# A local transformer stage on one core: another order on each engine, and a copy that changes engine

## The chip, the cores and the metric

The kernel runs on one core of a Trainium2 chip. A core has five engines with instruction streams of their own: TensorE (matrix multiplication, in the profile PE, its weight loads PEld), VectorE (DVE), ScalarE (ACT), GpSimd (POOL) and SyncE (SP), which issues the DMAs here. They meet at semaphores. TensorE writes to PSUM, eight banks of 128 partitions by 512 fp32; the rest lies in SBUF. The metric is the device time of one execution in microseconds (us).

## The reference, cut to what matters

The reference has four layers; each normalises its input, computes one mixing block and one gated block, and adds their product. The change lies in the gated block of the first layer, a local transformer of depth 6 on 16 sequences of 256 tokens with 128 channels:

```
for i in range(6):
    x = attn_layer(shift_tokens(x), Wqkv[i], q_scale[i], k_scale[i], Wo[i]) + x
    x = ffn_layer(shift_tokens(x), ln_g[i], ln_b[i], W1[i], b1[i], W2[i], b2[i]) + x
```

attn_layer projects to 16 heads of 64, divides queries and keys by their lengths, rotates them, scores each window of 32 tokens against itself and the window before, takes a masked softmax, mixes and projects out. ffn_layer is a normalisation, a GELU gate over 341 hidden columns and a projection. shift_tokens moves half of the channels one token on.

## The kernel before, in words

The stage is `local_transformer_stage`. All data is fp32. A tile is 128 tokens; a layer has 32 tiles, so there are 192 (TILES). The stage is a software pipeline over steps n, written out by hand as one loop on each engine: in step n tile n is projected, tile n-2 is transposed and scored, tile n-3 has its probabilities normalised, transposed and mixed, and tile n-4 is projected out. Every four tiles form a group, whose feed-forward part runs in steps at fixed lags: `measure_rows` at lag 9, `turn_rows` and `normalise_rows_of` at 11, `hidden` and its GELU at 12, `project_hidden` and `store_group` at 13. So steps come in four kinds, by the remainder of n by four: 0 has the hidden work, 1 measures rows and ends with the projection of the hidden group, 2 has nothing extra, 3 turns rows. Steps of odd n also turn x for the next sequence (`turn_x`).

TensorE's list of a plain step is: `project` Q0, turn of query half 0 (`turn_qk`, four transposes), `project` Q1, turn of query half 1, `project_out` of heads 0 to 3, turn of key half 0, heads 4 to 7, turn of key half 1, `project` K0, turn of probability half 0 (`turn_probs`), mask and first half of the scores, `project` K1, turn of probability half 1, second half of the scores, heads 8 and 9, first half of the mixture (`mix`), heads 10 to 15, second half of the mixture. In fp32 one product is two matrix instructions in the trace, so a part of four heads shows as x8 and a projection as x2.

The banks set the waits. All transposes go into one bank (`turn_bank`): the next may start when the copy of the one before has ended (`wait_turn_bank`). Projections, gates, values and the group's output take turns on two banks (`ring`): each waits until its predecessor but one has been read (`wait_ring`). Two banks hold scores, two the mixture, one the output rows. A mixture half goes from its two banks to SBUF by two copies, for both halves on ScalarE (`copy_mixed`); the output of a tile is added to its rows by `store` on VectorE, a step later. ScalarE has two tables: natural logarithm with exponential, and GELU; `gelu` loads the second before the first of three chunks and the first again after the third. The matrix shapes are whole-array (128 by 128) for projections, turns, outputs and hidden work, 64 rows by 32 columns for mask and scores, 64 rows by 128 columns for the mixture.

VectorE's order in a step is `sum_probs`, `store`, row normalisation, `rotate` Q0 and Q1, gate products, row measures, `rotate` K0, `shift_scores` (two maxima, two subtractions), `rotate` K1, `store_group`. GpSimd adds, clamps, refines the root and multiplies by it.

Of the kernel before, what the change touches and what calls it, by code (L numbers as in the profile page):

```python
# [885 lines left out]
def local_transformer_stage(core):  # L886
# [11 lines left out]
    with ExitStack() as ctx:  # L898
        def sb(name, shape, dt=F32):
# [6 lines left out]
                 "rec_ready", "p_ready", "u_done", "u_copied", "y_done", "stored", "v_copied", "m_done", "m_copied",  # L906
# [60 lines left out]
        for n in range(LAST_STEP):  # L967
# [4 lines left out]
            if group_at(n, 11) is not None:  # L972
                add_turn(("g", group_at(n, 11)), "cols_ready", group_at(n, 11) + 1)
# [3 lines left out]
            if n % 2 == 1 and n + 1 < TILES:  # L977
                add_turn(("x", (n + 1) // 2), "x_cols", n + 3)
            if n < TILES:
                for unit in (Q0, Q1):  # L980
                    add_ring(("p", n, unit), "rotated", UNITS * n + unit + 1)
# [34 lines left out]
        with nc.Block() as block:  # L1016
# [93 lines left out]
            def _(pe):  # L1110
# [61 lines left out]
                def mix(i, piece):  # L1172
# [4 lines left out]
                    if piece == 1 or i >= 1:  # L1177
                        pe.wait_ge(sem["u_copied"], 4 * i + 2 * piece)
# [8 lines left out]
                def project_out(i, heads):  # L1187
                    if heads.start == 0:
                        pe.wait_ge(sem["u_copied"], 4 * (i + 1))
# [4 lines left out]
                    for h in heads:  # L1194
                        last = nc.tensor.matmul(y_bank[:, 0:P], u[:, i % 2, h // 2, h % 2, :], m[:, h, :], start=(h == 0),  # L1195
                                                stop=(h == HEADS - 1))
                    if heads.stop == HEADS:
                        last.then_inc(sem["y_done"], 1)
# [49 lines left out]
                for n in range(LAST_STEP):  # L1248
                    now = lambda lag: 0 <= n - lag < TILES
                    if now(0):  # L1250
                        project(n, Q0)
                    if now(2):
                        turn_qk(n - 2, "q", 0)
                    if now(0):
                        project(n, Q1)
                    if now(2):
                        turn_qk(n - 2, "q", 1)
                    if now(4):
                        project_out(n - 4, range(0, 4))
                    if group_at(n, 12) is not None:  # L1260
                        hidden(group_at(n, 12), 0)
                    if now(2):
                        turn_qk(n - 2, "k", 0)
                    if now(4):
                        project_out(n - 4, range(4, 8))
                    if group_at(n, 12) is not None:
                        hidden(group_at(n, 12), 1)
# [15 lines left out]
                    if now(2):  # L1283
                        scores(n - 2, range(4, 8))
                    if now(4):
                        project_out(n - 4, range(8, 10))
                    if group_at(n, 11) is not None:
                        turn_rows(group_at(n, 11))
# [3 lines left out]
                    if now(3):  # L1292
                        mix(n - 3, 0)
# [12 lines left out]
            def _(act):  # L1306
# [43 lines left out]
                def copy_mixed(i, piece):  # L1350
                    act.wait_ge(sem["u_done"], 2 * i + piece + 1)
                    if i >= 2 and piece == 0:
                        act.wait_ge(sem["y_done"], i - 1)
                    for h in range(2):
                        to = u[:, i % 2, :, h, 64 * piece:64 * piece + 64].rearrange("p j (w q) -> p w j q", w=2)
# [24 lines left out]
                def gelu(q, c):  # L1380
                    n, k = INS[c], CH * q + c
                    if c == 0:
                        nc.scalar.preload_act_table_set("gelu_and_others")
# [11 lines left out]
                for n in range(LAST_STEP):  # L1395
                    now = lambda lag: 0 <= n - lag < TILES
                    if now(0):
                        square(n, Q0)
                    if now(2):
                        copy_turned("q", n - 2, 0)  # L1400
                    if n - 1 in root_number:
                        take_root(n - 1)
                    if now(0):
                        square(n, Q1)
                    if now(2):
                        copy_turned("q", n - 2, 1)
                    if group_at(n, 12) is not None:
                        gelu(group_at(n, 12), 0)
                    if now(2):
                        copy_turned("k", n - 2, 0)  # L1410
                    if group_at(n, 12) is not None:
# [1578 lines left out]
```

## Time and profile before

| | |
|---|---|
| Median of 3 runs | 5393.07 us (5383.29 to 5398.34) |
| The profiled execution's own time | 5392.81 us |
| Its span | 5391.0 us |
| Mean granted clock of TensorE | 0.934 of full speed |
| TensorE busy | 4720.6 us (88%) |
| VectorE busy | 3708.4 us (69%) |
| ScalarE busy | 2807.9 us (52%) |
| GpSimd busy | 2810.1 us (52%) |

The span is from the first to the last recorded instruction. An engine is busy while an instruction of its own runs; ends of matrix instructions are modelled, so that the time from one start to the next says more than a duration. The local transformer's projections run from 220 us to 3485 us.

### The profile page before, as it was taken

The numbers are of one execution on the slowest core, as the hardware profiler recorded it, in microseconds if no ns is written. First come the engines' busy times: TensorE is split into PE (matmuls) and PEld (weight loads), VectorE is DVE, ScalarE is ACT, GpSimd is POOL, SyncE is SP. The second block draws the span as 40 slices with busy tenths as digits, with TensorE's granted clock in tenths as the row PEclk, the third lists the DMA queues.
The fourth block names the chain that finished last, engine by engine and source line by source line (L and its number), as shares of the span: only waits on it lengthen the run. The fifth ranks groups of instructions, "written<-read, shape, count | busy, mean of one in ns | idle before, by whom it ended". The sixth has DMA issues, their size and how long they took to land. (4 is left out here: it accounts for less than half of the span.)

```text
span 5391.0 us, 143191 instructions
## 1 busy us (share of the span) xinstructions
PE 4720.6 (88%) x57069; PEld 3338.6 (62%) x57103; DVE 3708.4 (69%) x8589; ACT 2807.9 (52%) x6208; POOL 2810.1 (52%) x3349
## 2 busy tenths in 40 slices
PE   7699999999999999999999999955375999845886
PEld 3367676666667767666676667744363667623665
DVE  7677777777777777777777777746725656577443
ACT  2266666666666666666666666621023666641342
POOL 4477776777677767776777777701122333311000
PEclk9799999999999999999999999977587999967898
DMA  0211111111111111111111110000211000010012
GB/s 21 66 35 25 25 35 37 25 25 33 32 29 25 35 31 29 25 35 33 29 25 34 22 28 21 18 24 2 77 52 24 2 2 2 1 25 13 26 29 58
DMA packets 312165, 150.62 MB, mean 28 GB/s; under 512 B 146143, under 2 KB 301004, under 8 KB 311244
## 3 DMA queue, kind: packets, MB, share of 16 engines
q1 hardware_dynamic: 309451, 137.20, 10.5%
q8 instruction: 461, 7.55, 0.6%
q0 software_dynamic: 2048, 4.20, 0.3%
q14 instruction: 205, 1.67, 0.1%
HBM read 101.10 MB, written 27.41 MB: 24 GB/s over the span
## 5 line engine op out<-in xcount | busy, mean ns | idle before, releaser
L1450 POOL TENSOR_TENSOR loc_a<-loc_a,loc_b 128x512 f32<-128x512 f32 x768 | 977.2, 1272 | 598.3 <-DVE loc_b L1526 598.3
L1127 PE MATMUL psum<-loc_wqk,loc_xt 128*128 128x512 f32 x1536 | 837.6, 628 | 12.3 <-DVE loc_b L1526 5.9
L1195 PE MATMUL psum<-loc_m,xn_rows 128*128 128x128 f32 x6144 | 843.7, 280 | 3.8 <-DVE y_rows L1558 2.6
L1475 POOL TENSOR_TENSOR loc_a<-loc_a,loc_rn 128x512 f32<-128x512 f32 x768 | 784.9, 1043 | 0.1
L1195 PEld LDWEIGHTS psum<-loc_m,xn_rows 128*128 128x128 f32 x6144 | 745.6, 192 | 55.9 <-issue 36.0
L1319 ACT ACTIVATE loc_sq<-psum 128x512 f32<-128x512 f32 x768 | 456.1, 594 | 449.6 <-PE psum L1127 443.2
L1522 DVE TENSOR_TENSOR loc_a<-psum,loc_rope 128x512 f32<-128x512 f32 x768 | 523.9, 682 | 174.9 <-ACT loc_sq L1319 161.7
L1356 ACT COPY xn_rows<-psum 128x512 f32<-128x512 f32 x768 | 412.3, 589 | 326.6 <-PE psum L1183 324.3
L1482 POOL TENSOR_TENSOR xn_cols<-xn_cols,loc_rec 128x512 f32<-128x512 f32 x384 | 392.3, 1042 | 307.5 <-DVE loc_rec L1553 307.5
L1135 PEld LDWEIGHTS psum<-ident,loc_a 128*128 128x128 f32 x3072 | 347.7, 142 | 317.9 <-issue 307.1
L1526 DVE TENSOR_TENSOR loc_b<-psum,loc_rope 128x512 f32<-128x512 f32 x768 | 520.8, 678 | 0.0
L1530 DVE TENSOR_REDUCE loc_n<-loc_sq 128x8 f32<-128x512 f32 x768 | 517.1, 673 | 0.0
L1135 PE MATMUL psum<-ident,loc_a 128*128 128x128 f32 x3072 | 477.0, 278 | 10.4 <-ACT loc_qt L1337 7.2
L769 POOL TENSOR_TENSOR l2a_p<-l2a_p,l2a_rec 128x256 f32<-128x256 f32 (+1 forms) x256 | 211.5, 826 | 441.5 <-DVE l2a_rec L756 441.5
L1183 PE MATMUL psum<-xn_cols,loc_x 64*128 64x256 f32 x3072 | 435.6, 402 | 1.1 <-ACT xn_rows L1356 0.9
L1537 DVE TENSOR_REDUCE loc_top<-psum 128x8 f32<-128x512 f32 x384 | 247.3, 686 | 236.7 <-PE psum L1158 236.7
L1337 ACT COPY loc_kt<-psum 128x512 f32<-128x512 f32 x384 | 224.7, 585 | 306.2 <-PE psum L1135 306.2
L1158 PE MATMUL psum<-loc_kt,loc_qt 64*32 64x64 f32 x24576 | 333.8, 223 | 3.2 <-issue 2.5
L1158 PEld LDWEIGHTS psum<-loc_kt,loc_qt 64*32 64x32 f32 x24576 | 295.0, 105 | 50.8 <-issue 39.6
L1168 PEld LDWEIGHTS psum<-ident,xn_cols 128*128 128x128 f32 x1536 | 181.2, 141 | 225.1 <-issue 225.1
L1127 PEld LDWEIGHTS psum<-loc_wqk,loc_xt 128*128 128x128 f32 x1536 | 232.7, 191 | 122.2 <-issue 59.7
L1183 PEld LDWEIGHTS psum<-xn_cols,loc_x 64*128 64x128 f32 x3072 | 264.4, 186 | 67.2 <-issue 10.4
(370 smaller groups left out, 8532.2 us busy)
## 6 DMA issues: line engine op xcount, KB each, us to landing
loc_x<-loc_shifted SPq DMA_DIRECT2D x192, 256.0 KB, 4.0
loc_shifted<-y_rows SPq DMA_DIRECT2D x144, 64.0 KB
loc_wqk<-in_L_ffn_Wqkv SPq DMA_DIRECT2D x24, 256.0 KB, 3.8
x_rows<-y_rows SPq DMA_DIRECT2D x96, 64.0 KB
x_rows<-y_rows SPq DMA_DIRECT2D x96, 63.5 KB
moe_w<-in_L_ffn_W SPq DMA_DIRECT2D x16, 256.0 KB, 5.0
l3a_qk<-l3a_rot SPq DMA_DIRECT2D x16, 256.0 KB, 2.1
grp_w<-in_L_ffn_W SPq DMA_DIRECT2D x16, 256.0 KB, 4.2
```

Of the source, the lines that this page charges most:

```text
L1127: nc.tensor.matmul(ring("p", i, unit), xt[:, b % 2, t * P:(t + 1) * P], wqk[:, unit * 512:(unit + 1) * 512], start=True, stop=True).then_i ...
L1135: last = nc.tensor.transpose(turn_bank[:, j * P:(j + 1) * P], a[:, (UNITS * i + unit) % (3 * UNITS), j * P:(j + 1) * P], core.ident[:, :])
L1158: last = nc.tensor.matmul(score_bank[h][32 * w:32 * w + 32, 64 * j:64 * j + 64], qt[rows_h, i % 2, j, 32 * w:32 * w + 32], kt[rows_h, b % ...
L1183: last = nc.tensor.matmul(u_bank[h][:, 256 * v:256 * v + 256], x2[rows_h, b % 3, WPT * t + w, :], pt[rows_h, i % 2, :, 32 * w:32 * w + 32] ...
L1195: last = nc.tensor.matmul(y_bank[:, 0:P], u[:, i % 2, h // 2, h % 2, :], m[:, h, :], start=(h == 0), stop=(h == HEADS - 1))
L1319: nc.scalar.activation(sq[:, g % 2, :], ring("p", i, unit), ACT.Square).then_inc(sem["squared"], 1)
L1356: nc.scalar.copy(to, u_bank[h].rearrange("p (w j q) -> p w j q", w=2, j=PAIRS)).then_inc(sem["u_copied"], 1)
L1450: nc.gpsimd.tensor_tensor(part, part, b_[:, g % 2, :], ALU.add).then_inc(sem["added"], 1)
L1475: nc.gpsimd.tensor_tensor(part, part, rn[:, i % 2, 8 * unit:8 * unit + 8].rearrange("p (h e) -> p h e", e=1).to_broadcast([P, 8, DH]), ALU ...
L1522: nc.vector.tensor_tensor(a[:, g % (3 * UNITS), :].rearrange("p (h d) -> p h d", d=DH), src.rearrange("p (h d) -> p h d", d=DH), cos, ALU. ...
L1526: nc.vector.tensor_tensor(b_[:, g % 2, :].rearrange("p (h s d) -> p h s d", s=2, d=32), halves, sin, ALU.mult).then_inc(sem["rotated"], 1)
L1530: nc.vector.tensor_reduce(n2[:, i % 2, 8 * unit:8 * unit + 8], sq[:, g % 2, :].rearrange("p (h d) -> p h d", d=DH), AX.X, ALU.add).then_in ...
```

## The change

TensorE: both query projections stand first; the output is projected in four parts of four heads, three between turns and one before the second mixture; the hidden work is in one piece behind the second key turn; both halves of the scores stand behind the second probability turn, with the first mixture between them; rows are turned behind x. ScalarE: the root is taken before the first query turn is copied; the GELU table is loaded before the second query turn is copied, and the three GELUs stand behind the copies of the keys; `copy_mixed` copies the first half only; rows are copied behind x. VectorE: a new `keep_mixed` copies the second half (semaphore `u_kept`); keys are rotated ahead of the maxima; `store` takes tile n-4, behind them; rows are normalised behind the query rotations. GpSimd: the root is refined ahead of the probabilities' normalisation.

```diff
@@ TensorE
                     if now(0):
                         project(n, Q0)
+                        project(n, Q1)
                     if now(2):
                         turn_qk(n - 2, "q", 0)
-                    if now(0):
-                        project(n, Q1)
+                    if now(4):
+                        project_out(n - 4, 0)
                     if now(2):
                         turn_qk(n - 2, "q", 1)
                     if now(4):
-                        project_out(n - 4, range(0, 4))
-                    if group_at(n, 12) is not None:
-                        hidden(group_at(n, 12), 0)
+                        project_out(n - 4, 1)
...
                     if now(2):
                         turn_qk(n - 2, "k", 1)
                     if group_at(n, 12) is not None:
-                        hidden(group_at(n, 12), 2)
+                        for c in range(CH):
+                            hidden(group_at(n, 12), c)
                     if now(0):
                         project(n, K0)
                     if now(3):
                         turn_probs(n - 3, 0)
-                    if now(2):
-                        mask_scores(n - 2)
-                        scores(n - 2, range(0, 4))
                     if now(0):
                         project(n, K1)
                     if now(3):
                         turn_probs(n - 3, 1)
                     if now(2):
+                        mask_scores(n - 2)
+                        scores(n - 2, range(0, 4))
+                    if now(3):
+                        mix(n - 3, 0)
+                    if now(2):
                         scores(n - 2, range(4, 8))
...
                     if now(4):
-                        project_out(n - 4, range(10, 16))
+                        project_out(n - 4, 3)
+                    if group_at(n, 11) is not None:
+                        turn_rows(group_at(n, 11))
@@ ScalarE
                     if now(0):
                         square(n, Q0)
+                    if n - 1 in root_number:
+                        take_root(n - 1)
                     if now(2):
                         copy_turned("q", n - 2, 0)
-                    if n - 1 in root_number:
-                        take_root(n - 1)
                     if now(0):
                         square(n, Q1)
+                    if group_at(n, 12) is not None:
+                        nc.scalar.preload_act_table_set("gelu_and_others")
                     if now(2):
                         copy_turned("q", n - 2, 1)
...
                         copy_turned("k", n - 2, 1)
                     if group_at(n, 12) is not None:
-                        gelu(group_at(n, 12), 2)
+                        for c in range(CH):
+                            gelu(group_at(n, 12), c)
...
-                    if now(3):
-                        copy_mixed(n - 3, 1)
@@ GpSimd
                     if n - 1 in root_number:
                         clamp(n - 1)
+                        refine_root(n - 1)
@@ VectorE
+                def keep_mixed(i):
+                    dve.wait_ge(sem["u_done"], 2 * i + 2)
+                    if i >= 2:
+                        dve.wait_ge(sem["y_done"], i - 1)
+                    for h in range(2):
+                        to = u[:, i % 2, :, h, 64:128].rearrange("p j (w q) -> p w j q", w=2)
+                        nc.vector.tensor_copy(to, u_bank[h].rearrange("p (w j q) -> p w j q", w=2, j=PAIRS)).then_inc(sem["u_kept"], 1)
...
                     if now(3):
                         sum_probs(n - 3)
-                    if now(5):
-                        store(n - 5)
-                    if group_at(n, 11) is not None:
-                        normalise_rows_of(group_at(n, 11))
                     if now(0):
                         rotate(n, Q0)
                         rotate(n, Q1)
+                    if group_at(n, 11) is not None:
+                        normalise_rows_of(group_at(n, 11))
...
                     if now(0):
                         rotate(n, K0)
+                        rotate(n, K1)
                     if now(2):
                         shift_scores(n - 2)
-                    if now(0):
-                        rotate(n, K1)
+                    if now(4):
+                        store(n - 4)
+                    if now(3):
+                        keep_mixed(n - 3)
```

The first output part of a tile now waits for both `u_copied` and `u_kept`, the first mixture for `u_kept` of the tile before, the second mixture for the two ScalarE copies of the first.

## Rows read from the trace of the kernel before

**Rows 1.** Busy time by engine, 500 us of the stage; then clock, DMA share, GB/s.
```profile
1000.00:1500.00 500.00, 495.81 (x6640) 349.47 (x6640) 385.67 (x709) 312.41 (x602) 358.34 (x438) 1.00 0.13 31
```

**Rows 2.** Timeline, TensorE, step of remainder 2: start, duration, line, operation, count.
```profile
1952.69 1.02 PE L1127 MATMUL psum<-loc_wqk,loc_xt 128*128 128x512 f32 x2
1953.55 0.60 PE L1135 MATMUL psum<-ident,loc_a 128*128 128x128 f32 x4
1953.99 1.02 PE L1127 MATMUL psum<-loc_wqk,loc_xt 128*128 128x512 f32 x2
1954.97 0.63 PE L1135 MATMUL psum<-ident,loc_a 128*128 128x128 f32 x4
1956.38 0.61 PE L1135 MATMUL psum<-ident,loc_a 128*128 128x128 f32 x4
1959.15 0.63 PE L1168 MATMUL psum<-ident,xn_cols 128*128 128x128 f32 x4
1959.71 0.41 PE L1145 MATMUL psum<-loc_window_mask,loc_pick 64*32 64x512 bf16 x8
1960.71 1.12 PE L1127 MATMUL psum<-loc_wqk,loc_xt 128*128 128x512 f32 x2
1961.67 0.60 PE L1168 MATMUL psum<-ident,xn_cols 128*128 128x128 f32 x4
1962.20 0.86 PE L1158 MATMUL psum<-loc_kt,loc_qt 64*32 64x64 f32 x64
1964.70 1.60 PE L1195 MATMUL psum<-loc_m,xn_rows 128*128 128x128 f32 x12
1966.23 1.13 PE L1183 MATMUL psum<-xn_cols,loc_x 64*128 64x256 f32 x8
1967.30 1.12 PE L1127 MATMUL psum<-loc_wqk,loc_xt 128*128 128x512 f32 x2
```

**Rows 3.** Timeline, VectorE and ScalarE, the same step.
```profile
1952.89 0.69 DVE L1598 TENSOR_TENSOR y_rows<-psum,y_rows 128x512 f32<-128x512 f32 x1 [3.08 <-PE psum L1242]
1954.24 0.58 ACT L1337 COPY loc_qt<-psum 128x512 f32<-128x512 f32 x1
1954.71 0.25 ACT L1342 ACTIVATE loc_log<-loc_n 128x36 f32<-128x36 f32 x1
1963.10 1.29 DVE L1537 TENSOR_REDUCE loc_top<-psum 128x8 f32<-128x512 f32 x2 [1.31 <-PE psum L1158]
```

**Rows 4.** Timeline, TensorE and ScalarE, a step of remainder 0 (hidden work).
```profile
1982.65 1.13 PE L1127 MATMUL psum<-loc_wqk,loc_xt 128*128 128x512 f32 x2
1986.37 1.28 ACT L1383 ACT_TABLE_LOAD   x1
1987.67 0.69 ACT L1387 ACTIVATE x_rows<-psum,loc_b 128x512 f32<-128x512 f32 x1
1989.94 1.88 PE L1233 MATMUL psum<-x_rows,loc_w 128*128 128x512 f32 x4
1991.00 0.69 ACT L1387 ACTIVATE x_rows<-psum,loc_b 128x512 f32<-128x512 f32 x1 [1.17 <-PE psum L1233]
1993.15 0.68 ACT L1387 ACTIVATE x_rows<-psum,loc_b 85x512 f32<-85x512 f32 x1 [0.27 <-PE psum L1233]
1993.89 1.12 PE L1127 MATMUL psum<-loc_wqk,loc_xt 128*128 128x512 f32 x2
2002.97 1.13 PE L1127 MATMUL psum<-loc_wqk,loc_xt 128*128 128x512 f32 x2
```

**Rows 5.** Groups by line, whole span: count, busy us, mean ns, idle before, releaser.
```profile
L1319 ACT ACTIVATE loc_sq<-psum 128x512 f32<-128x512 f32 x768 | 456.1, 594 | 449.6 <-PE psum L1127 443.2 <-DVE loc_n L1530 5.9
L1591 DVE SCALAR_TENSOR_TENSOR x_rows<-psum,loc_b,x_rows 128x512 f32<-128x512 f32 x144 | 107.9, 750 | 213.7 <-PE psum L1233 209.9 <-ACT x_rows L1387 3.9
L790 DVE COPY l2a_ot<-psum 128x512 f32<-128x512 f32 x64 | 43.6, 681 | 5.6 <-PE psum L709 5.6
L1558 DVE TENSOR_TENSOR y_rows<-psum,y_rows 128x128 f32<-128x128 f32 x192 | 44.0, 229 | 14.1 <-PE psum L1195 13.8
```

More of the change, by code:

```diff
@@ L1185, in mix, with project_out @@
                     last.then_inc(sem["u_done"], 1)
-                def project_out(i, heads):
-                    if heads.start == 0:
-                        pe.wait_ge(sem["u_copied"], 4 * (i + 1))
+                def project_out(i, part):
+                    if part == 0:
+                        pe.wait_ge(sem["u_copied"], 2 * (i + 1))
+                        pe.wait_ge(sem["u_kept"], 2 * (i + 1))
                         if i % NT == 0:
@@ L1193, in project_out @@
                             pe.wait_ge(sem["stored"], i)
-                    for h in heads:
+                    for h in range(4 * part, 4 * part + 4):
                         last = nc.tensor.matmul(y_bank[:, 0:P], u[:, i % 2, h // 2, h % 2, :], m[:, h, :], start=(h == 0),
                                                 stop=(h == HEADS - 1))
-                    if heads.stop == HEADS:
+                    if part == 3:
                         last.then_inc(sem["y_done"], 1)
@@ L1264, in _ @@
                     if now(4):
-                        project_out(n - 4, range(4, 8))
-                    if group_at(n, 12) is not None:
-                        hidden(group_at(n, 12), 1)
+                        project_out(n - 4, 2)
                     if now(2):
@@ L1283, in _ @@
                     if now(2):
+                        mask_scores(n - 2)
[3 more added lines that the diff above has]
+                    if now(2):
                         scores(n - 2, range(4, 8))
[L1285 to L1288, printed above, removed]
                     for half in range(2):
@@ L1424, in _ @@
                         copy_turned("p", n - 3, 1)
-                    if group_at(n, 11) is not None:
-                        copy_rows(group_at(n, 11))
+                        copy_mixed(n - 3)
                     for half in range(2):
@@ L1429, in _ @@
                             copy_values(n // NT, half)
-                    if now(3):
-                        copy_mixed(n - 3, 0)
                     if n % 2 == 1 and n + 1 < TILES:
                         copy_x((n + 1) // 2)
+                    if group_at(n, 11) is not None:
+                        copy_rows(group_at(n, 11))
                     if now(2):
@@ L1436, in _ @@
                         exps(n - 2, 1)
-                    if now(3):
-                        copy_mixed(n - 3, 1)
                     if starts(n, 3) is not None:
@@ L1616, in _ @@
                         rotate(n, Q1)
+                    if group_at(n, 11) is not None:
+                        normalise_rows_of(group_at(n, 11))
                     if group_at(n, 12) is not None:
```

30 lines of the change are left out of this document (10 added, 20 removed).

## The prediction

> **What bounds the kernel now.** The table of windows comes first: in a stretch of 500 us in the middle of the local transformer stage TensorE is busy for 495.8 us, VectorE for 386, GpSimd for 358, ScalarE for 312, and the granted clock is 1.00, its 2.4 GHz level [rows 1]. So a step costs what TensorE needs for its list in order, and another engine matters only where it makes TensorE wait. The timeline of TensorE shows what that is for one plain step (its remainder by four is 2), from 1952.69 to 1967.30, 14.61 us [rows 2]. I read its start-to-start times, since modelled ends overlap. Three things show.
>
> First, a projection takes 0.86 behind full-array work (1952.69 to 1953.55) and 0.96 behind the scores (1960.71 to 1961.67); four transposes take 0.44 (1953.55 to 1953.99), but 0.56 before the mask, which starts the 64-row, 32-column work (1959.15 to 1959.71). Entering a tiled shape costs about 0.12, leaving it 0.10.
>
> Second, there is one bank for transposes, so ScalarE must empty it before the next four. From a turn to the next is 1.42 (1953.55 to 1954.97), then 1.41 (to 1956.38). ScalarE shows why: the copy of the first turn starts at 1954.24, 0.69 behind its turn, and ends at 1954.82; the next turn is at 1954.97, 0.15 later [rows 2, 3]. What lies between two turns is free up to 0.98. A projection there (0.86) leaves TensorE waiting 0.12; eight output matmuls (0.89 to 0.93) nearly fill it.
>
> Third, the hidden step (remainder 0) takes 20.32, from 1982.65 to 2002.97 [rows 4]. A plain step with its start behind tiled work would be 14.71, so its six hidden matmuls cost 5.6. There ScalarE loads the GELU table at 1986.37 for 1.28, and GELU follows at 1987.67: nothing waits for that load, since it lies under an output part and the first hidden pair.
>
> **The change, part by part.** The sum is made against the profiled execution: 5392.81 us, of which the span is 5391.0; the median of the runs, 5393.07, is the same within 0.01%.
>
> *Fewer changes of shape.* Before, a step enters and leaves tiled work four times (mask with first scores; second scores; first mixture; second mixture): eight changes. After, the scores stand around the first mixture without full-array work between: enter, scores to mixture, mixture to scores, leave, and the second mixture's two: six. The trace shows no change from 64x32 straight to 64x128. If those two are free, four changes of 0.11 go, 0.44 a step; if each costs an entry and an exit, nothing goes. I take the middle, each at one change: 0.22 saved, 42 us over 192 steps; between 0 and 84. The Trainium skill, "TensorEngine Tiling (Array Packing)", Key Properties, says that a change of tiling mode, not only of tile, drains the engine; by that rule the two direct changes are paid too, which is the value taken, and the rows show the price only against full-array work.
>
> *Projections adjacent.* The second query projection leaves the turn loop: the wait of 0.12 goes. In exchange a third output part fills a loop that it leaves 0.04 short of, and K1, now between the turns of the probabilities, runs into the same loop 0.09 short. So +0.01 a step. Together with the shapes: -0.21 a step, -40 us.
>
> *Second projection behind a stored group.* In steps of remainder 2 the bank that Q1 needs is freed by the addition of the gated rows, at 1952.89 for 0.69, so at 1953.58, or 0.89 behind the start [rows 2, 3]. Before, Q1 came at 1.30; now it wants to come at 0.86, and starts at about 1.05: +0.2, 48 times, +9 us (0 to +15).
>
> *GELU table load ahead.* It moves from behind the copy of the second query turn to ahead of it; the copies of the two key turns and all GELUs are queued behind it, and the one turn bank makes TensorE wait. From the first turn: copy starts at 0.69, lasts 0.58, square of Q1 0.59 [rows 3, 5], load 1.28 [rows 4], copy of the second turn 0.58, 0.15 to the first key turn: 3.87, or 3.8 with the overlap of neighbours on ScalarE. Undisturbed that turn comes at 1.42 + 1.41 = 2.83 [rows 2]. All that TensorE has there is one output part, already in the 2.83. So a stall of 1.0 in each of 48 hidden steps, +49 us; at most 1.28 (61 us), and 0 if the turn is late for another reason.
>
> *Three hidden pairs in a row.* Gate and value share two banks, so each gate waits for the GELU before it and each value for the product before it. From a gate to its GELU is 1.06 (1989.94 to 1991.00), a GELU takes 0.69, the bank's next user starts 0.06 later (1993.15 + 0.68 to 1993.89) [rows 4], the product takes 0.75 [rows 5]. So gate 0 at 0, GELU to 1.75, gate 1 at 1.8 where 1.72 were possible; value 1 at 2.8, gate 2 at 3.7, value 2 at 4.7, K0 at 5.65. The second table load then holds the square of K0 and the copy behind it, and the second probability turn is 0.15 late. 5.8 in all against 5.6 before: +0.2, +10 us; between 5.16 (six at 0.86: -22 us) and +0.45 (each handover at 0.15: +22 us).
>
> *VectorE copies the second mixture.* It gains two copies a step of some 0.68, the nearest row being its copy of 128x512 from PSUM in another stage [rows 5]. They cost nothing while the first output part of the next step doesn't wait for them. From the start of the second scores: 0.90 to the maxima (1962.20 to 1963.10), 1.29 for the two maxima [rows 2, 3] and, by that row, as much for the two subtractions; the store 0.23, two copies 1.36 [rows 5], 0.15 to TensorE: 5.2, less some 0.1 at each of three joints, where neighbours on VectorE overlap. TensorE gets there after scores 0.8, eight output matmuls 1.04 (12 in 1.53), mixture 1.07, two projections 1.82, a turn 0.44: 5.17 [rows 2]. Cover 0 to 0.3. Where the rows are normalised VectorE is later, but there TensorE also turns rows and x. I take 0; if the path is 0.5 longer, 0.3 is lost in every step, +58 us. ScalarE loses two copies a step (0.58 for one of that size [rows 3]); TensorE did not wait for these, so nothing is gained.
>
> *At no cost either way.* The root goes ahead of the first copy: the square of Q0 can start 1.06 into the step (as GELU behind a gate [rows 4]) and ends at 1.65, logarithm and exponential add some 0.5 (0.25 for the first [rows 3]), and the first query turn, now at 1.82, can be copied at 2.5: cover 0.3; each 0.1 beyond it costs 0.1 in every turn loop's start, 19 us. On GpSimd the four small refining operations go ahead of the probabilities; the first probability turn still comes 5.6 behind the first query turn (1953.55 to 1959.15 [rows 2]), and 142 of 500 us are free there [rows 1]; late, it would cost the same 19 us for each 0.1. Rows are stored a step earlier, and SP's queue, which issues the DMAs that wait for them, gets its release earlier, never later. Rows turned last are still four transposes; what now waits behind them is the second mixture, which needs nothing of theirs.
>
> Sum: -40 + 9 + 49 + 10 = +28, 5421 us. Steps of remainder 0 go from 20.3 to 21.4, of 1 and 3 shorter by 0.2, of 2 as before.
>
> **The rivals.**
>
> *A. Changes between scores and mixture are free.* For it: both use 64 rows of the array. Against: other widths, and the drain named above. It gives -42: 5379.
>
> *B. The load is covered (the other side).* Place: the first key turn of the hidden step. If ScalarE has its slack there, because the second query turn comes over 1.0 later than reckoned, or copies run beside the load, the 49 us go: 5372, faster. It decides at a stall of 0.45: below that the change doesn't lose. Against: ScalarE's entries start one behind another around both loads [rows 4]. With A too it is 5330.
>
> *C. VectorE's copies arrive late.* For: a cover of 0.3 at best. Against: VectorE has 114 of 500 us free [rows 1]. Price above: 5479.
>
> *D. The load costs more than its row.* After it GELU starts 0.02 later [rows 4], so the trace shows no such tail, and I give it little: 1.38 more, 48 times, is 66 us, 5487. The Trainium skill, "ScalarE: Activation LUTs", What ACT_TABLE_LOAD costs, has a load of about 1283 ns, which the trace agrees with, and a drain of about 1380 ns on top, which it does not.
>
> **How the numbers follow.** Forecast 0.42, A 0.23, B 0.15, A with B 0.05, C 0.12, D 0.03. About 0.3%, 16 us, is what a measurement here tells from no change. Slower takes C, D and the forecast but for its lower edge (its own range is 5400 to 5445): 0.50. Same takes that edge and most of A: 0.25. Faster takes B, both, and the rest of A: 0.25. The range 5365 to 5465 leaves out A with B, C and D, at 0.20.
>
> **What would show it.** Right: in the hidden step the load stands between the square of Q1 and the copy of the second query turn, and TensorE pauses for 1 us before the first key turn, 48 times; plain steps are 14.4 to 14.6 long; no wait of an output part on VectorE. Wrong: no such pause, mixture and scores back to back without a gap of 0.1, or TensorE waiting for the second copy in plain steps.

## The result and the profile after

The changed kernel takes 5457.16 us (median of 4 runs, 5456.70 to 5457.48), the kernel before 5392.26 beside it: a ratio of 1.0122, interval 1.0104 to 1.0139. It is slower by 65 us, where the forecast was 28 more. The sign and the range held; the size did not.

| | before | after |
|---|---|---|
| Span of the profiled execution | 5391.0 us | 5455.7 us |
| TensorE busy | 4720.6 us (88%) | 4710.4 us (86%) |
| VectorE busy | 3708.4 us (69%) | 4002.8 us (73%) |
| ScalarE busy | 2807.9 us (52%) | 2684.0 us (49%) |
| GpSimd busy | 2810.1 us (52%) | 2813.4 us (52%) |
| Step of remainder 0 (hidden) | 20.34 us | 21.72 us |
| Remainder 1 | 17.77 us | 17.66 us |
| Remainder 2 (plain) | 14.70 us | 14.67 us |
| Remainder 3 (rows turned) | 15.40 us | 15.47 us |

Steps are means, from the start of Q0 to the start of the next Q0, over 39 to 45 of 48 of each kind (those are left out that a change of layer makes longer by microseconds, and the first). Their differences add up to 1.32 us for each group of four, 63 us in 48 groups: nearly the whole loss (the two spans differ by 64.7 us), and all of it in the hidden step.

The table of windows, same 500 us and same columns as [rows 1]:

```profile
1000.00:1500.00 500.00, 486.25 (x6450) 342.31 (x6449) 418.40 (x747) 288.44 (x535) 350.63 (x430) 0.99 0.12 29
```

The granted clock is 0.99, its 2.4 GHz level as before. TensorE, which had 4 us of idle time there, now has 14, and has done 190 fewer products. So it waits. The waits of TensorE in the kernel after (releaser: us in all, times, longest):

```profile
PE psum L1135 <- ACT loc_qt L1336: 36.9, 48, 3.9
PE psum L1158 <- issue: 23.1, 50, 1.3
PE psum L1198 <- issue: 22.8, 31, 1.4
PE psum L1198 <- DVE xn_rows L1542: 8.8, 6, 3.1
```

Three places: a key turn that waits for the copy of a query turn, 48 times (foreseen); the second scores, which pause for nothing that the profile shows (not foreseen); and an output part, which waits for VectorE's copy (foreseen as free). Of the first two the kernel before has little, and its output parts wait once for VectorE (2.6 us):

```profile
PE psum L1135 <- ACT loc_qt L1337: 7.2, 4, 3.8
PE psum L1158 <- issue: 2.5, 8, 0.7
```

One hidden step after, from 2014.20. TensorE, to hold against [rows 4]:

```profile
2014.20 1.98 PE L1127 MATMUL psum<-loc_wqk,loc_xt 128*128 128x512 f32 x4
2016.02 0.60 PE L1135 MATMUL psum<-ident,loc_a 128*128 128x128 f32 x4
2016.84 1.13 PE L1198 MATMUL psum<-loc_m,xn_rows 128*128 128x128 f32 x8 [0.21 <-issue]
2017.80 0.60 PE L1135 MATMUL psum<-ident,loc_a 128*128 128x128 f32 x4
2018.24 1.06 PE L1198 MATMUL psum<-loc_m,xn_rows 128*128 128x128 f32 x8
2019.89 0.63 PE L1135 MATMUL psum<-ident,loc_a 128*128 128x128 f32 x4 [0.60 <-ACT loc_qt L1336]
2021.75 5.84 PE L1236 MATMUL psum<-x_rows,loc_w 128*128 128x512 f32 x12
2027.43 1.02 PE L1127 MATMUL psum<-loc_wqk,loc_xt 128*128 128x512 f32 x2
```

ScalarE in the same step:

```profile
2017.25 0.60 ACT L1318 ACTIVATE loc_sq<-psum 128x512 f32<-128x512 f32 x1
2017.87 1.28 ACT L1403 ACT_TABLE_LOAD   x1
2019.16 0.59 ACT L1336 COPY loc_qt<-psum 128x512 f32<-128x512 f32 x1
```

The load stands where the prediction put it, the copy behind it ends at 2019.75, and the key turn follows 0.14 later. VectorE, from the step before on:

```profile
2005.16 4.21 DVE L1578 TENSOR_SCALAR loc_rows<-x_rows,loc_mv,loc_rn 128x128 f32<-128x128 f32 x4
2009.30 0.68 DVE L1512 TENSOR_TENSOR loc_a<-psum,loc_rope 128x512 f32<-128x512 f32 x1
2012.87 1.27 DVE L1527 TENSOR_REDUCE loc_top<-psum 128x8 f32<-128x512 f32 x2
2015.46 1.27 DVE L1542 COPY xn_rows<-psum 128x512 f32<-128x512 f32 x2
```

No entry has idle time before it: VectorE runs without a gap from the four row normalisations, 4.21 long, to the two copies of the second mixture, 1.2 from start to the next instruction. They end at 2016.73, the output part starts at 2016.84; behind the turn at 2016.02 it would have started at 2016.46. The view names no engine for this wait ("issue"). That it is VectorE's copies is read from their end: in 38 of 39 hidden steps the output part starts 0.10 behind it. The first output part stands 1.17 behind the turn before it in the mean of 45 hidden steps (0.44 in all others), the third transposes 1.68 behind the second output part (0.93 in all others), the six hidden matmuls take 5.69.

### The profile page after: what moved, and what is told of

Same layout as the page of the kernel before. It is cut to its first block and busy times, and to the rows that moved or that the text cites. A ratio compares the mean times of both kernels' runs of the same rounds, so it can differ in the third digit from the quotient of the medians.

```text
span 5455.7 us, 143424 instructions
## 1 busy us (share of the span) xinstructions
PE 4710.4 (86%) x57103; PEld 3329.0 (61%) x57103; DVE 4002.8 (73%) x8973; ACT 2684.0 (49%) x5824; POOL 2813.4 (52%) x3349
## 5 line engine op out<-in xcount | busy, mean ns | idle before, releaser
L1198 PE MATMUL psum<-loc_m,xn_rows 128*128 128x128 f32 x6144 | 826.1, 278 | 32.0 <-issue 22.8
L1127 PE MATMUL psum<-loc_wqk,loc_xt 128*128 128x512 f32 x1536 | 791.1, 615 | 10.9 <-ACT loc_m L1367 4.6
L1455 POOL TENSOR_TENSOR loc_tmp<-loc_root 128x36 f32<-128x36 f32 x194 | 47.9, 247 | 686.9 <-ACT loc_root L1343 686.9
L1127 PEld LDWEIGHTS psum<-loc_wqk,loc_xt 128*128 128x128 f32 x1536 | 246.6, 193 | 198.2 <-issue 130.7
L1347 ACT ACTIVATE xn_cols<-xn_cols 128x512 f32<-128x512 f32 x384 | 235.2, 630 | 258.7 <-DVE xn_cols L1532 258.5
L1355 ACT COPY xn_rows<-psum 128x512 f32<-128x512 f32 x384 | 206.2, 589 | 287.5 <-PE psum L1185 287.5
L1168 PEld LDWEIGHTS psum<-ident,xn_cols 128*128 128x128 f32 x1536 | 165.6, 141 | 272.3 <-issue 270.4
```

Source lines behind the costliest of these rows:

```text
L1127: nc.tensor.matmul(ring("p", i, unit), xt[:, b % 2, t * P:(t + 1) * P], wqk[:, unit * 512:(unit + 1) * 512], start=True, stop=True).then_i ...
```

## The experiments

All are the changed kernel with the edit named. The kernel before, measured beside them, had a median of 5396.92 us beside e1 to e4, 5392.22 beside e5 to e8 and 5393.97 beside e9 and e10; ratios are to these. Differences between two experiments, or to the change's 5457.16, are differences of medians, and a few us of them can be such shifts.

**e1: rows normalised at the head of VectorE's step again.**

```diff
+                    if group_at(n, 11) is not None:
+                        normalise_rows_of(group_at(n, 11))
                     if now(3):
                         sum_probs(n - 3)
...
-                    if group_at(n, 11) is not None:
-                        normalise_rows_of(group_at(n, 11))
```

> The changed kernel, but VectorE normalises a group's rows at the head of its step, ahead of the sums of the probabilities. Theory: in the changed kernel the loss of 65 us has three places: the first output part of a hidden step waits for VectorE's copies (0.73 us on average, 48 times, 35 us), because the four row operations now run beside GpSimd's long ones and take 4.2 us instead of 2.7; the key turn waits for the GELU table (0.75, 36 us); TensorE pauses without a semaphore within the second scores (some 0.2 a step). At the head of the step GpSimd is waiting or at its short root operations, so the four should take under 2.7 us and the wait at the first output part should go; the wait behind the table then grows from 0.75 to 1.0, so some 23 us of 35 come back: 5434. Rival: VectorE's list is too long with the two copies, wherever the rows stand: the row operations stay at 4 us or the wait stays, 5457.

Measured 5428.17 us, ratio 1.0058 [1.0035, 1.0081]. The wait at the first output part is gone (0.44), and the stall at the key turn is now 1.00 (1.93 against 0.93), where it was 0.75 in the change: the two delays had overlapped by that quarter. The waits in e1:

```profile
PE psum L1135 <- ACT loc_qt L1336: 45.3, 50, 3.2
PE psum L1198 <- issue: 2.6, 3, 1.4
```

The row normalisation itself, from the views of one tile of the kernels before, after and e1, in this order (count: shortest/median/longest in ns):

```profile
L1580 DVE TENSOR_SCALAR loc_rows<-x_rows,loc_mv,loc_rn x192: 332/366/1150, 385.2 to 3555.5; 128x128 f32<-128x128 f32 x192
```
```profile
L1578 DVE TENSOR_SCALAR loc_rows<-x_rows,loc_mv,loc_rn x192: 336/1079/1310, 389.6 to 3621.1; 128x128 f32<-128x128 f32 x192
```
```profile
L1578 DVE TENSOR_SCALAR loc_rows<-x_rows,loc_mv,loc_rn x192: 333/338/384, 382.9 to 3588.3; 128x128 f32<-128x128 f32 x192
```

The same instruction on the same data takes three times as long where the change put it. GpSimd beside it in the kernel after, at the time of the 4.21 above:

```profile
2005.01 1.05 POOL L1466 TENSOR_TENSOR loc_a<-loc_a,loc_rn 128x512 f32<-128x512 f32 x1
2006.01 1.28 POOL L1441 TENSOR_TENSOR loc_a<-loc_a,loc_b 128x512 f32<-128x512 f32 x1
2007.23 3.06 POOL L1466 TENSOR_TENSOR loc_a<-loc_a,loc_rn 128x512 f32<-128x512 f32 x3
```

Each of four normalisations takes about as long as one GpSimd operation (1.02 to 1.28).

**e8: GpSimd's operations short in the steps that normalise rows** (that part of the rotated queries and keys is left out).

```diff
-                    part = a[:, g % (3 * UNITS), :]
-                    nc.gpsimd.tensor_tensor(part, part, b_[:, g % 2, :], ALU.add).then_inc(sem["added"], 1)
+                    part = a[:, g % (3 * UNITS), 0:w]
+                    nc.gpsimd.tensor_tensor(part, part, b_[:, g % 2, 0:w], ALU.add).then_inc(sem["added"], 1)
...
+                    w = 512 if group_at(n, 11) is None else 64
```

> The changed kernel, and in the 48 steps that normalise rows GpSimd adds and scales only 64 of 512 columns of two query additions and four normalisations (the rest of them is left out). Theory: VectorE's row normalisation is 1079 ns instead of some 340 because GpSimd's long operations run beside it and not because of its place; with those short it takes 330 to 400 ns each, the wait of the first output part in hidden steps goes (0.44 to the turn before it), the stall at the first key turn rises to about 1.0 as without the late rows: 5425 to 5437. Rival, the normalisation is slow for its place or its operands: 1079 ns as before and 5450 to 5460.

Measured 5427.98 us, ratio 1.0071 [1.0056, 1.0086]; key-turn stall 1.00 and no wait at the first output part. One hidden step, first query turn, two output parts and key turn, and the rows:

```profile
1028.17 0.60 PE L1135 MATMUL psum<-ident,loc_a 128*128 128x128 f32 x4
1028.60 1.06 PE L1198 MATMUL psum<-loc_m,xn_rows 128*128 128x128 f32 x8
1030.00 1.06 PE L1198 MATMUL psum<-loc_m,xn_rows 128*128 128x128 f32 x8
1031.93 0.63 PE L1135 MATMUL psum<-ident,loc_a 128*128 128x128 f32 x4 [0.88 <-ACT loc_qt L1336]
```
```profile
L1579 DVE TENSOR_SCALAR loc_rows<-x_rows,loc_mv,loc_rn x192: 336/342/349, 389.6 to 3588.9; 128x128 f32<-128x128 f32 x192
```

The place is as in the change; only GpSimd's length is different. So GpSimd's long operations make this one of VectorE's slow. Not every one: the reduction of loc_sq, which lies in SBUF too, takes 675 ns beside them as without. The Trainium skill, "SBUF — State Buffer", Who interferes with whom, says that an operation of this kind on VectorE can want the port pair that it shares with GpSimd, and that whoever comes second waits for the other's whole instruction; one normalisation to one GpSimd operation agrees with it.

**e2: both table loads of hidden steps left out, squares in place of GELU** (so the gate is another function).

```diff
-                        nc.scalar.preload_act_table_set("gelu_and_others")
...
-                    nc.scalar.activation(gel[0:n, k % 2, :], ring("gate", q, c)[0:n, :], ACT.Gelu,
+                    nc.scalar.activation(gel[0:n, k % 2, :], ring("gate", q, c)[0:n, :], ACT.Square,
...
-                        nc.scalar.preload_act_table_set("natural_log_exp_and_others")
```

> The changed kernel without both table loads of the hidden steps; GELU is replaced by Square, which the resident table has, so the hidden part of the output is another. Theory: the wait before the first key turn (0.75) and the 0.14 before the second probability turn go, 48 times: some 43 us, 5414; the 0.73 before the first output part stays. If the load were covered, as the rival has it, nothing moves: 5457. If copies behind a load were slowed by more than its 1.28 us, over 61 us would come back: under 5396.

Measured 5417.16 us, ratio 1.0037 [1.0023, 1.0051]. The key turn is on time (0.93), the second probability turn 0.98 instead of 1.06 behind its projection, the wait at the first output part stays (1.11):

```profile
PE psum L1198 <- issue: 24.1, 36, 1.4
```

The loads cost some 40 us here.

**e3: hidden pairs, GELUs and the first load between the turns, as before.**

```diff
                         project_out(n - 4, 1)
+                    if group_at(n, 12) is not None:
+                        hidden(group_at(n, 12), 0)
...
-                    if group_at(n, 12) is not None:
-                        nc.scalar.preload_act_table_set("gelu_and_others")
                     if now(2):
                         copy_turned("q", n - 2, 1)
+                    if group_at(n, 12) is not None:
+                        nc.scalar.preload_act_table_set("gelu_and_others")
+                        gelu(group_at(n, 12), 0)
...
```

> The changed kernel with the three hidden pairs, their GELUs and the table load placed between the turns as in the kernel before. Theory: the load lies under an output part and the first hidden pair again, and the hidden steps lose their 0.75 and 0.14: some 40 us come back, 5417; the wait for VectorE's copies stays. Rival: with three output parts between the turns it is the hidden chain (each gate behind a GELU) that sets the length, wherever the load stands: 5457 to 5450.

A miss for the theory: 5467.07 us, ratio 1.0132 [1.0112, 1.0152]; against the 1.0122 of the change, whose interval it overlaps, nothing is gained. The stall at the key turn is gone, but the hidden matmuls now wait for VectorE:

```profile
PE psum L1236 <- DVE loc_b L1523: 36.3, 79, 0.6
```

One step of e3, TensorE, second output part to key turn:

```profile
2016.89 1.06 PE L1198 MATMUL psum<-loc_m,xn_rows 128*128 128x128 f32 x8
2018.24 1.10 PE L1236 MATMUL psum<-x_rows,loc_w 128*128 128x512 f32 x2 [0.29 <-DVE loc_b L1523]
2019.94 1.12 PE L1236 MATMUL psum<-x_rows,loc_w 128*128 128x512 f32 x2 [0.60 <-DVE loc_b L1523]
2020.90 0.60 PE L1135 MATMUL psum<-ident,loc_a 128*128 128x128 f32 x4
```

Gate and value need the banks of Q0 and Q1, which a late VectorE has not yet rotated. In the change the load's stall had hidden that: VectorE had caught up by the time the hidden block came. So taking the load away alone only moves TensorE's wait. How much of the new wait is due to the late rows, the next run shows.

**e6: both moves undone** (the edits of e1 and e3).

> The changed kernel with two of its moves undone: VectorE normalises the rows at the head of its step again, and the hidden pairs, the GELUs and the first table load stand between the turns as before. Theory: the +1.4 of a hidden step is two delays on two engines that hide each other, the late row normalisation on VectorE (0.7 at the first output part, and 1.3 at the hidden pairs when the load no longer covers it) and the load ahead of the second query turn's copy (0.75). With both undone, a hidden step takes 20.1 to 20.3 instead of 21.7 and no output part or hidden matmul waits for VectorE: 5457 - 48 x 1.5 = 5385, between 5375 and 5392. Rival 1, the waits of the hidden matmuls come from the hidden order itself and not from late rows: a hidden step of 21.2 or more, 5425 to 5440. Rival 2, VectorE is late because of the two copies it took over, wherever the rows stand: the wait at the first output part stays, 5420 or more.

Measured 5394.24 us (11 runs), ratio 1.0005 [0.9996, 1.0015]: 63 us less than the change, and the same as before. It is 2 us over the range of the theory. Waits of TensorE:

```profile
PE psum L1158 <- issue: 29.9, 62, 2.0
PE psum L1236 <- DVE loc_b L1523: 16.3, 40, 0.6
```

The hidden step is 20.45, and its first pair still waits 0.6 for the second query's bank: 16.3 of e3's 36.3 us stay with the rows early, so rival 1 had a part of it. What the change saved in shapes is gone in the first of these lines, on which the next two runs bear.

**e4: a quarter of the scores left out** (the last two of eight head pairs, all in the second half).

```diff
-                        scores(n - 2, range(4, 8))
+                        scores(n - 2, range(4, 6))
```

> The changed kernel, leaving out the last two of eight pairs of heads from the scores (they keep the mask alone), so that the second half of the scores has 64 instructions instead of 128. Theory: the pauses of TensorE within the second scores, which no semaphore explains, are a lack of instructions: 288 of them in 2.9 us, with mask, scores and mixture back to back. With 64 fewer they should nearly vanish (under 10 of the 47 left), and the half should take 0.40 on average. Rival: they come with the step from the mixture to the scores, whatever follows; then as many stay. The time itself falls by 0.39 a step, 75 us, plus up to 30 for the pauses: 5350 to 5382.

One run: 5387.61 us, over the range expected, in part since the first output part of hidden steps waits longer here (1.50 behind the turn instead of 1.17). The pauses more than halve, but do not go, where the theory had fewer than 10:

```profile
PE psum L1158 <- issue: 8.7, 21, 1.0
```

**e7: e6 with the fourth output part between the first mixture and the second scores.**

```diff
                         mix(n - 3, 0)
+                    if now(4):
+                        project_out(n - 4, 3)
                     if now(2):
                         scores(n - 2, range(4, 8))
...
-                    if now(4):
-                        project_out(n - 4, 3)
```

> As e6_rows_first_spread, and the fourth output part stands between the first mixture and the second half of the scores. Theory of instruction supply: TensorE pauses in the second scores where a block of 256 instructions ends inside a dense stretch of mask, scores, mixture and scores; eight slow output matmuls between give it time, so that fewer than 12 of some 45 pauses over 0.15 us are left in the scores (2 to 5 us of 21). Against it, two more changes between full-array and tiled work come in, 0.10 to 0.22 a step more than the direct ones: the time is that of e6 plus 0 to 20 us. Rival, the pauses come from VectorE reading the first scores' bank beside: about as many pauses as in e6, and the time is that of e6 plus 20 to 40.

The pauses go, as the theory has it; two are left, one of them at the edge of the stage:

```profile
PE psum L1198 <- issue: 55.8, 93, 1.4
PE psum L1227 <- ACT loc_xt L1314: 42.1, 45, 0.9
PE psum L1158 <- issue: 3.1, 2, 2.6
```

The time is a miss: 5490.15 us, ratio 1.0187 [1.0172, 1.0201], 96 more than e6. The second scores come 1.09 later, and with them VectorE's maxima, subtractions and copies: in steps of remainder 1 and 3 the first output part stands 1.20 behind its turn instead of 0.44, and turned rows wait for the copies of x (42 us). VectorE had no such slack: in these steps of the change its copies end 0.43 ahead of the output part, 0.33 more than the 0.10 that it needs.

**e5: ScalarE copies the second mixture, behind the exponentials.**

```diff
                         exps(n - 2, 0)
                         exps(n - 2, 1)
+                    if now(3):
+                        copy_mixed(n - 3, 1)
...
-                    if now(3):
-                        keep_mixed(n - 3)
```

> The changed kernel, but ScalarE copies the second half of the mixture again, behind the exponentials, and VectorE does not. Theory: in the new order the first output part stands ahead of the second query turn, and copies behind the exponentials come about 1.0 later than VectorE's; they also hold the square of Q0, the root and the copy of the first query turn. So every step loses 0.5 to 0.9 at its start: 5550 to 5630. Rival, the copies cost VectorE time that TensorE waits for, and ScalarE has room: 5420 or less.

Measured 5516.32 us, ratio 1.0231 [1.0212, 1.0249]: slower, as expected, by less than expected. Steps of remainder 1 and 3 grow by 0.4, those of remainder 2 not at all. The turns wait for ScalarE:

```profile
PE psum L1135 <- ACT loc_qt L1336: 80.4, 173, 3.9
```

So it is not the copy on VectorE that is wrong: behind the exponentials on ScalarE it costs more. Another place on ScalarE was not run.

**e9: e6, and in hidden steps the queries are rotated ahead of the sums of the probabilities.**

```diff
+                    hidden_step = group_at(n, 12) is not None
+                    if hidden_step and now(0):
+                        rotate(n, Q0)
+                        rotate(n, Q1)
                     if now(3):
                         sum_probs(n - 3)
-                    if now(0):
+                    if not hidden_step and now(0):
                         rotate(n, Q0)
                         rotate(n, Q1)
```

> As e6_rows_first_spread, and in hidden steps VectorE rotates both query halves ahead of the sums of the probabilities. Theory: what is left over in a hidden step there is the first value, which waits 0.6 for the bank of the second query projection, because VectorE first sums probabilities for 1.5; with the rotations first that wait goes (first pair to key turn 1.72 to 1.80 instead of 2.32), the later sums have 5 us until the first probability turn: 5394 - 48 x 0.55 = 5368, between 5360 and 5378, faster than the kernel before. Rival, the probabilities come late through GpSimd and the first probability turn waits instead: 5390 or more.

Measured 5371.09 us, ratio 0.9957 [0.9944, 0.9971]: 0.4% faster than the kernel before, within the range expected. The first pair to the key turn is 1.72, the hidden step 19.80, and the wait of the hidden matmuls is gone; the pauses in the scores stay:

```profile
PE psum L1158 <- issue: 30.6, 63, 2.4
```

**e10: e9 with the second table load ahead of the exponentials.**

```diff
-                    if c == CH - 1:
-                        nc.scalar.preload_act_table_set("natural_log_exp_and_others")
...
+                    if group_at(n, 12) is not None:
+                        nc.scalar.preload_act_table_set("natural_log_exp_and_others")
                     if now(2):
                         exps(n - 2, 0)
```

> As e9_queries_first, and the second table load of a hidden step stands ahead of the exponentials instead of behind the third GELU. Theory: the second probability turn, 0.14 late behind that load, comes on time (0.93 instead of 1.07), and ScalarE is idle ahead of the exponentials: 7 us less than e9, 5361. Rival, the load holds the exponentials and with them the sums of the next step: the same as e9 or up to 20 us more.

Measured 5371.47 us, ratio 0.9956 [0.9943, 0.9970]. The second probability turn comes earlier, 0.98 behind its projection instead of 1.07, but the time is that of e9; the 7 us expected (0.09 x 48 = 4 by this interval) are within what two medians differ by.

## Why the prediction was right in its direction and wrong in its size

The loss of 63 us in steps, against the terms of the sum:

| | predicted | measured |
|---|---|---|
| Fewer shapes, projections adjacent, second projection behind a stored group | -31 | -45, as the remainder |
| GELU table load ahead of the second query turn's copy | +49 | +36 (0.75 x 48) |
| Hidden pairs in a row, second load | +10 | +8 (0.03 and 0.13, x 48) |
| VectorE copies the second mixture | 0 | +35 (0.73 x 48) |
| Pauses in the second scores | not named | +29 |
| Sum | +28 | +63 |

The first row is what the others leave of 63; it was not measured by itself. The 0.03 is 5.69 for the six hidden matmuls against 5.66 before. The two rows that were missing make 64 us. That the time lies inside the range all the same owes much to luck: against the sum, the shapes gave 14 more, the load took 13 less and the hidden pairs 2 less. Without that the loss would be 92 us, a time of 5485, over the range.

The prediction's own signs are mixed. TensorE pauses before the first key turn 48 times, as it said, but "no wait of an output part on VectorE" failed in hidden steps, and "mixture and scores back to back without a gap of 0.1", a sign of being wrong, came true. Undisturbed plain steps take 14.41, in its 14.4 to 14.6; with the pauses their mean is 14.67.

**The step that failed** is "VectorE copies the second mixture", taken at 0: "Where the rows are normalised VectorE is later, but there TensorE also turns rows and x." The copies themselves cost what was reckoned, 1.2 start to start, and behind steps without rows nothing waits for them: the first output part stands 0.44 behind its turn. But I took the row normalisation as moved at its own length. Behind the rotations it runs beside GpSimd's long operations, and a group of four takes 4.21 (median, first start to last end) instead of 1.14 in e1. Before, it took 2.69: 100 of the 192 instructions lay near 350 ns and 92 at 0.8 to 1.15 us (median 366, mean 712), so the trace of before already showed both lengths of this instruction, and I didn't ask why. e1 and e8 take this term away from two sides, by place and by GpSimd's length, and give 29 us each. Rival C had the place, copies that arrive late, but priced them for every step and by another cause; its 5479 is not this.

This term and the pauses hide each other in part. In the 22 of 40 hidden steps with no pause in the second scores just before them, the first output part stands 1.52 (median) behind its turn; in the 17 where these scores lost 0.71 in the mean, it stands 0.82 behind. TensorE, held up by a pause, then waits that much less for VectorE. Without any pauses this row would be about 1.08 x 48 = 52 us, by an estimate from the 1.52.

**The load** was right in place and cause, and in size where VectorE is on time: 1.00 (e1, e8), as reckoned. Beside the late rows only 0.75 of it shows, since both delay the same turn loop. Rivals B (the load covered) and D (a tail behind the load) fall: the copy at 2019.16 starts 0.01 after the load's end.

**The hidden pairs** were right: 5.69 against 5.65 reckoned, and the second probability turn 0.13 late against 0.15.

**The shapes.** Rival A's mechanism held. The two direct changes show no price: first scores to mixture 0.77, as to a projection before; mixture to second scores 1.06, as to a projection; second scores 0.79 when nothing pauses. Their middle price should have been 0. In steps of remainder 1 the shortest is 17.27 after and 17.66 before, 0.39 saved where I took 0.21. In the other two kinds without hidden work a wait takes part of it back. In remainder 2 (14.41 against 14.60) the second query projection waits for its bank, as reckoned:

```profile
1983.91 2.07 PE L1127 MATMUL psum<-loc_wqk,loc_xt 128*128 128x512 f32 x4
1985.82 0.60 PE L1135 MATMUL psum<-ident,loc_a 128*128 128x128 f32 x4
```

The two take 1.91, where twice the 0.86 of [rows 2] would be 1.72: 0.19 lost against 0.2 reckoned. In remainder 3 (15.16 against 15.31) it is the turn of the rows, which the prediction had at no cost: "Rows turned last are still four transposes". They stand behind x now, and the one turn bank must first be emptied of x. The second copy of x, and TensorE:

```profile
2012.07 0.37 ACT L1311 COPY loc_xt<-psum 64x255 f32<-64x255 f32 x1
2011.48 1.06 PE L1198 MATMUL psum<-loc_m,xn_rows 128*128 128x128 f32 x8
2012.58 0.63 PE L1227 MATMUL psum<-ident,loc_rows 128*128 128x128 f32 x4
```

In 45 of 48 such steps the turn starts 0.14 behind the end of that copy. The eight output products ahead of it take 1.10 where the prediction's row for eight has 0.89: some 0.2 lost, 10 us in 48 steps by this estimate. With these two waits added the three kinds save 0.35 to 0.39 a step.

**The pauses** were missing. Adjacent scores were priced by shape changes alone, as if TensorE's instructions came at any rate. The dense stretch of a step, TensorE after:

```profile
2007.64 0.41 PE L1145 MATMUL psum<-loc_window_mask,loc_pick 64*32 64x512 bf16 x8
2007.87 0.84 PE L1158 MATMUL psum<-loc_kt,loc_qt 64*32 64x64 f32 x64
2008.64 1.14 PE L1185 MATMUL psum<-xn_cols,loc_x 64*128 64x256 f32 x8
2009.71 0.41 PE L1158 MATMUL psum<-loc_kt,loc_qt 64*32 64x64 f32 x18
2010.57 0.71 PE L1158 MATMUL psum<-loc_kt,loc_qt 64*32 64x64 f32 x46 [0.45 <-issue]
```

144 products and as many weight loads in 3.1 us, and a pause of 0.45 in the middle of 64 alike products. It is not at the same product in each step. Counting TensorE's recorded products from one pause to the next (those over 0.15 us) gives 250, 626, 251, 876, 1127, 251 and so on. All 49 distances, and all 61 in e6, lie within a twentieth of a whole multiple of 125, and no pause lies over 6 products from an even spacing of 125.0 through the whole stage. 125 products are 250 instructions with their weight loads. The DMA queues of the kernel after (packets, MB, share) have one for instructions:

```profile
q8 instruction: 461, 7.55, 0.6%
```

That is 16.4 KB a packet, and TensorE's 57103 recorded products with as many weight loads make 248 for each of the 461. So the pauses lie where one block of instructions ends and the next begins, and only where that falls into the second scores. With the even spacing one can count such ends: in the kernel after, 95 lie in second scores and 45 of them pause, 98 lie in first scores and none does; in the kernel before, whose second scores follow transposes, 8 of 97 pause.

Mean excess of the second scores is 0.77 us a group after and 0.17 before, 29 us more in 48. e7, with eight slow products in between, takes the pauses away. e4 says less: with half the products, half as many ends (45; the spacing there is 124.5) lie in the second scores, and the same share of them (21) pauses. That supply is the cause is shown by the spacing and by e7, and the first scores, which never pause, agree; why only about half of the ends in the second scores pause, and how long a block takes to come, stays open.

The Trainium skill, "Runtime: NRT & Kernel Launch", Instruction fetch mechanics, has refills of 16 KiB, 256 instructions, which agrees; it also says that fetching is hidden because instructions are issued more slowly than they arrive, which 23 us of pauses here do not bear out.

In e6, with both delays undone, the median steps of the four kinds are shorter than before by 0.08, 0.34, 0.19 and 0.15, 36 us in 48 groups. Its pauses are 0.9 us a group where the kernel before has 0.17, 35 us more, and take nearly all of that back. That is why e6 only equals the kernel before, and what is left of the change pays only when e9 frees the hidden step.

## What to carry to other kernels

Before moving an instruction on VectorE, ask what GpSimd does at its new place: an instruction whose duration has two levels in the trace (366 median, 712 mean) may depend on its neighbours, and then moves at either price. When two delays meet on one path, undo both before judging either: e3 alone gained nothing, on top of e1 it gained some 30 us. And packing small products together saves shape changes only as far as their instructions arrive; pauses named "issue" at an even count of products were the sign here.

## What the runs showed of the hardware

A VectorE normalisation of 128x128 in SBUF takes 342 ns (median) beside GpSimd operations of some 0.3 to 0.4 us (e8) and 1079 beside GpSimd's of 1.02 to 1.28 us (after); VectorE's operations from PSUM and its reduction from SBUF kept 0.68 us beside the long ones. TensorE's change from 64x32 products to 64x128 ones and back showed no cost in start-to-start times (0.77 and 1.06, as before a projection). A GELU table load took 1.28 us on ScalarE, and the next copy started 0.01 behind it. TensorE paused by 0.16 to 1.26 us at ends of blocks of some 250 of its instructions, at 2.4 GHz and with nothing else waited for, where 144 small products came in 3.1 us; at the 98 such ends in the first scores, behind transposes, it did not.
